# Reloading and splitting rows inside the last attention blocks, and a new tile order for the final aggregation, in a graph-attention kernel

## The chip, the cores and the metric

The kernel runs on one NeuronCore of a Trainium2 chip. The metric is the device time of one execution in microseconds, as the median over executions; less is better.

## What is computed

Input are node features `x` (4096 x 128), a dense 0/1 adjacency matrix `adj` (4096 x 4096), and the weights of a two-layer graph attention and of one graph convolution. Everything is float32.

```python
def _gat_layer(h, adj, W, b):                      # twice
    att = h @ h.T / sqrt(128)
    A = softmax(where(adj > 0, att, -9e15), axis=1)
    A = A * 0.5;  A[d, d] += 0.5                   # d: the diagonal
    nf1 = sum(adj[:, 0] != 0)
    A[:nf1] = identity rows                        # rows that don't attend
    return relu(A @ (h @ W.T + b))

h = relu(layernorm(x));  x1 = x + _gat_layer(_gat_layer(h, adj, W0, b0), adj, W1, b1)
z = relu(layernorm(x1))
a_hat = adj + eye;  dinv = a_hat.sum(1) ** -0.5
out = x1 + (dinv[:, None] * a_hat * dinv[None, :]) @ z @ Wg.T + bg
```

## The kernel before

**Sizes and names.** Nodes come in `NJ` = 32 tiles of 128 and in `NB` = 8 blocks of `BW` = 512. A block has `RT` = 4 tiles. Every float32 operand of a large product is split into a rounded high part and a low remainder (`high`, `low`, 128 x 4096 each), and `product3` (L852) makes high x high, high x low and low x high, so one product costs three matmuls.

**Attention** (`attention` on each engine: L439 ACT, L718 DVE, L939 PE). For each of 8 blocks of rows there are `UNITS` = 16 units, each with two tiles of columns. A unit goes through four engines: PE makes its scores into one half of the PSUM tile `pS` (`scores`, L915: six matmuls of 512 columns, called "a score unit" below), ACT takes the exponential into `prob` (L445), DVE multiplies it by the adjacency bits (L727), and PE multiplies the result by `feat` (`mix`, L919: sixteen matmuls of 129 columns, accumulated in `pAcc` over the block). PE makes the scores of unit g+1 ahead of the mix of unit g. Behind each block ACT copies `pAcc` out (`keep_acc`, L419) and DVE finishes the block in small steps that lie inside the next block's units (`epilogue`, L589; in layer 1 also `norms`, `low_of_h1`; in layer 2 `residual`, `statistics`, `add_self_loops`, `means`, `variances`, `scales`, `shifts`, `normal`, which make x1 and `z`).

**First seam, between the two attentions.** The rows that layer 1 produces overwrite `high` and `low`, which its own scores still read, so blocks 0 to 6 wait in DRAM (`hiT_dram`, `loT_dram`). SP reloads them, fourteen transfers of 256 KB, once the last score unit is done (L277 to L282). PE then makes `feat` of layer 2, eight groups of twelve matmuls of 128 columns (`make_feat`, L864), into the four halves of `pS`; DVE adds the bias and moves each group out (`keep_feat`, L534). Between groups 2 and 3 PE turns the last block's rows (`turn_h1`, L932) and ACT and DVE split them (`high_of_h1`, L431, `low_of_h1`, L632). DVE finds the largest norm, PE turns it, and DVE decides whether the scores are safe without a row maximum (`range_known`, L753). Each engine reads that flag and branches (`second_attention`, L229): here the plain side is taken, and its end jumps over the code of the guarded side.

**Second seam and the aggregation.** After the second attention the rows of `z` are split into `z_high` (`high_of_z`, ACT, L470) and `z_low` (`low_of_z`, DVE, L794), which lie where `high` and `low` were. The adjacency bytes are widened to 32 bits, one tile of 128 x 512 at a time, into a ring of `SLOTS` = 4 buffers `adj_wide`, by ACT or DVE (`widen`, L475 and L801; `wide_on_act`, L221, says which: ACT has every fourth tile in block 0 and every second tile later). PE makes two matmuls of 512 columns per tile (L1001, L1002), 32 tiles for each of 8 blocks. Then `keep_agg` (ACT, L481), `project` (PE, L981, product with Wg) and `finish` (DVE, L807) end the block, and SP stores it. The last block's epilogue of layer 2 runs on DVE among the first widenings. POOL adds the last bias to all of x1 in eight operations (L365) once x1 and `bg_all` have been loaded; the load of `bg_all` is issued when the last `z` is made (L303).

What sets the order is the program text of each engine: each queue runs in order, and semaphores join them.

## Time and profile before

| | us |
|---|---|
| median of 3 executions | 1043.73 |
| lowest, highest | 1043.66, 1049.9 |
| the profiled execution, its own time | 1044.5 |
| its span, first to last instruction | 1042.7 |
| busy in it: PE, DVE, ACT, POOL | 999.7, 520.0, 500.9, 52.2 |
| mean granted TensorE clock, as a share of full speed | 0.983 |

A row of the timeline has the start in microseconds from the start of the span, the duration, engine, line, operation, output <- inputs and count; in brackets stands how long the engine was idle before it, and what ended that. Matmul ends are modelled and overlap the next start, so distances between starts are used for their pace.

### The profile page before, as it was taken

The page shows a single profiled execution, that of the slowest core. Times are in us where ns is not written, and L with a number is a line of the kernel's source. Part 1 is how long each engine was busy: PE and PEld are TensorE (multiplying, and loading weights), DVE is VectorE, ACT ScalarE, POOL GpSimd, SP SyncE. Part 2 cuts the span into 40 slices and gives each one's busy share as a digit, 9 for nine tenths or more (in the row PEclk, how much of TensorE's full clock was granted, in tenths as well). Part 3 has the DMA queues.
Part 4 walks back from the last instruction along what each step waited for, and adds up shares of the span by engine and source line. Part 5 has one row for each costly group of instructions (what it writes and reads, how often), then busy time and mean ns, then how long its engine had stood idle before and what let it go on. Part 6 is the DMA issues. An engine that isn't in the chain of part 4 may idle for free.

```text
span 1042.7 us, 15596 instructions
## 1 busy us (share of the span) xinstructions
PE 999.7 (96%) x6486; PEld 899.4 (86%) x6486; DVE 520.0 (50%) x887; ACT 500.9 (48%) x690; POOL 52.2 (5%) x42
## 2 busy tenths in 40 slices
PE   2899999999999999999999999999999999789998
PEld 2789999999999999988999999999999999558886
DVE  5643535353545454543445455555555454674443
ACT  3366666666666666621333333333333333346665
POOL 1120000000000000004200000000000000040000
PEclk9999999999999999996999999999999999899999
DMA  7378788998888888740000000000000000200000
GB/s 205 101 197 197 208 227 206 220 209 221 208 220 219 214 216 210 188 146 14 1 1 11 11 11 11 11 12 11 14 15 14 11 11 12 93 14 11 21 21 21
DMA packets 100876, 103.21 MB, mean 99 GB/s; under 512 B 72768, under 2 KB 79680, under 8 KB 100672
## 3 DMA queue, kind: packets, MB, share of 16 engines
q1 hardware_dynamic: 97888, 99.71, 36.9%
q10 hardware_dynamic: 2832, 2.43, 0.8%
q8 instruction: 53, 0.87, 0.4%
q14 instruction: 23, 0.19, 0.1%
q0 software_dynamic: 80, 0.02, 0.0%
HBM read 77.48 MB, written 7.86 MB: 82 GB/s over the span
## 4 chain that ended last, share of the span: by engine, by line
PE 92%; DVE 5%; DMA 1%; ACTq 1%; ACT 1%; issue 1%; SPq 0%; DVEq 0%
PE pAcc L926 43%; PE pS L855 12%; PE pS L853 12%; PE pS L854 12%; PE pAcc L1001 5%; PE pAcc L1002 5%; DVE adj_wide L805 1%; PE pMisc L985 1%; DMA w_in<-in_L_gnn_W_dram 1%; DVE h_in L523 1%; DVE prob L727 1%; ACTq L374 1%; DMA low<-loT_scratch 1%; ACT prob L445 0%; PE pTurn L936 0%
## 5 line engine op out<-in xcount | busy, mean ns | idle before, releaser
L727 DVE TENSOR_TENSOR prob<-prob,adjT 128x1024 f32<-128x1024 f32 x256 | 315.5, 1232 | 424.7 <-ACT prob L445 424.0
L926 PEld LDWEIGHTS pAcc<-feat,prob 128*128 128x128 f32 x4096 | 495.9, 192 | 25.8 <-DVE prob L727 5.5
L926 PE MATMUL pAcc<-feat,prob 128*128 128x129 f32 x4096 | 499.3, 275 | 3.8 <-DVE prob L727 3.6
L445 ACT ACTIVATE prob<-pS 128x1024 f32<-128x1024 f32 x256 | 261.9, 1023 | 416.5 <-PE pS L855 416.5
L853 PE MATMUL pS<-high 128*128 128x512 f32 x512 | 223.6, 437 | 2.7 <-issue 2.0
L855 PE MATMUL pS<-high,low 128*128 128x512 f32 x512 | 203.8, 398 | 0.0
L854 PE MATMUL pS<-low,high 128*128 128x512 f32 x512 | 200.4, 391 | 0.0
L384 ACT ACTIVATE nat<-chunk 128x1024 uint8<-128x1024 f32 x128 | 134.4, 1050 | 2.4 <-DMA adjT<-nat 2.2
L855 PEld LDWEIGHTS pS<-high,low 128*128 128x128 f32 x512 | 96.6, 189 | 22.2
L1001 PE MATMUL pAcc<-adj_wide,z_high 128*128 128x512 f32 x256 | 105.5, 412 | 9.1 <-DVE adj_wide L805 6.5
L853 PEld LDWEIGHTS pS<-high 128*128 128x128 f32 x512 | 97.7, 191 | 14.2 <-issue 3.2
L854 PEld LDWEIGHTS pS<-low,high 128*128 128x128 f32 x512 | 97.9, 191 | 12.0
L1002 PE MATMUL pAcc<-adj_wide,z_low 128*128 128x512 f32 x256 | 103.0, 402 | 0.0
L479 ACT ACTIVATE adj_wide<-adjT 128x512 fp32r<-128x512 uint8 x120 | 75.1, 631 | 54.3 <-PE pAcc L1002 54.3
L805 DVE CAST adj_wide<-adjT 128x512 fp32r<-128x512 uint8 x136 | 65.4, 490 | 58.8 <-PE pAcc L1002 56.0
L1001 PEld LDWEIGHTS pAcc<-adj_wide,z_high 128*128 128x128 f32 x256 | 49.2, 192 | 27.3 <-DVE adj_wide L805 12.8
L1002 PEld LDWEIGHTS pAcc<-adj_wide,z_low 128*128 128x128 f32 x256 | 49.4, 193 | 10.4
L341 POOL TENSOR_TENSOR rstd<-var_eps,minus_half 128x4 f32<-128x4 f32 x8 | 8.3, 1035 | 395.8 <-DVE var_eps L657 395.8
L356 POOL TENSOR_TENSOR dinv<-deg,minus_half 128x32 f32<-128x32 f32 x1 | 5.5, 5463 | 423.9 <-DVE deg L757 423.9
L384 ACT ACTIVATION_READ_ACCUMULATOR nat<-chunk 128x1 f32 x128 | 24.7, 193 | 0.0
L335 POOL TENSOR_TENSOR mixed<-mixed,feat 128x516 f32<-128x516 f32 x12 | 20.8, 1737 | 0.9
L610 DVE SCALAR_TENSOR_TENSOR mixed<-mixed,share,feat 128x128 f32<-128x128 f32 x64 | 18.2, 348 | 0.1
(92 smaller groups left out, 359.1 us busy)
## 6 DMA issues: line engine op xcount, KB each, us to landing
chunk<-in_adj_dram SPq DMA_DIRECT2D x128, 512.0 KB, 4.3
x_in<-in_x_dram ACTq DMA_DIRECT2D x4, 512.0 KB, 11.8
adjT<-nat SPq DMA_TRANSPOSE x128, 3.2
x_block<-in_x_dram SPq DMA_DIRECT2D x8, 256.0 KB, 2.8
x_scratch<-x_block SPq DMA_DIRECT2D x8, 256.0 KB, 2.0
x<-x_scratch SPq DMA_DIRECT2D x1, 2048.0 KB, 7.8
out_dram<-res SPq DMA_DIRECT2D x8, 256.0 KB, 2.1
hiT_scratch<-highT SPq DMA_DIRECT2D x7, 256.0 KB, 5.0
```

The costliest lines, as they stand in the source:

```text
L335: nc.gpsimd.tensor_tensor(feat_total[:, :, :], before, feat[:, RT * grp:RT * (grp + 1), :], ALU.add)\
L384: nc.scalar.activation(nat[:, k % NATS, :], chunk[:, k % CHUNKS, :], ACT.Copy, accum_out=deg_part[:, t, c:c + 1]).then_inc(cast_done, 1)
L445: nc.scalar.activation(prob[:, u % 2, :, :], pS[:, u % 2, :, :], ACT.Exp, scale=SCALE).then_inc(exp_ready[L], 1)
L479: nc.scalar.activation(adj_wide[:, t % SLOTS, :], adj_tile(b, t), ACT.Copy).then_inc(wide_by_act, 1)
L727: nc.vector.tensor_tensor(pr, pr, adj_unit(b, u), ALU.mult).then_inc(prob_ready[L], 1)
L805: nc.vector.tensor_copy(adj_wide[:, t % SLOTS, :], adj_tile(b, t)).then_inc(wide_by_dve, 1)
L853: nc.tensor.matmul(dst, a_high, b_high, start=True, stop=False)
L854: nc.tensor.matmul(dst, a_high, b_low, start=False, stop=False)
L855: return nc.tensor.matmul(dst, a_low, b_high, start=False, stop=True)
L926: mm = nc.tensor.matmul(pAcc[:, t // 2, (t % 2) * W:(t % 2 + 1) * W], prob[:, buf, h, t * P:(t + 1) * P], feat[:, 2 * u + h, :], start=(fi ...
L1001: nc.tensor.matmul(pAcc[:, b % 2, :], z_high[:, t, :], adj_wide[:, t % SLOTS, :], start=(t == 0), stop=False)
L1002: nc.tensor.matmul(pAcc[:, b % 2, :], z_low[:, t, :], adj_wide[:, t % SLOTS, :], start=False, stop=(t == NJ - 1)).then_inc(adj_used, 1)
```

## The change

**First seam.** SP may reload block b of the rows as soon as the last block's scores have passed those tiles, instead of after the last score unit. The eight groups of `make_feat` now go to `pMisc`, `pTurn` and the two halves of `pAcc` instead of `pS`, and wait for the bank's last reader by a rule of their own. So `pS` is free, and PE makes the first two score units of the second attention there: unit 0 between groups 1 and 2, unit 1 between groups 5 and 6. On DVE the first four epilogue steps now stand ahead of `keep_feat(1, 0)`, and the safety flag ahead of the last two `keep_feat`.

**Second seam.** `high_of_z` and `low_of_z` of groups 0 to 6 move into the last block of the second attention (`split_at`: after units 3, 5, ... 15). `adj_wide` moves from the place of `prob` to that of `z` tiles 8 to 23. The aggregation takes the tiles in the order `AGG`: tiles 0 to 27 of block 0, tiles 0 to 27 of block 1, then the last four tiles of both, then blocks 2 to 7 as before. For the first 28 tiles ACT widens two of three, afterwards every second. The accumulators move to `pS`. The epilogue of the last block is spread on DVE over its widenings among the first 24 tiles.

**End.** `keep_agg`, `project`, `finish` and the store of the last block are done in two halves.

```diff
-        adj_wide, _, _ = place("adj_wide", [P, SLOTS, BW], F32R, offset=prob_at)
+        adj_wide, _, _ = place("adj_wide", [P, SLOTS, BW], F32R, offset=z_at + 2 * RT * P * 4)
...
+        KEEP, PROJECT, FINISH = 11, 16, 22
...
+            return pAcc[:, grp % 2, :] if L == 0 else (pMisc[:, :], pTurn[:, :], pMisc[:, :], pAcc[:, 0, :])[grp] if grp < 4 else pAcc[:, 1 - grp % 2, :]
...
+        LATE = NJ - RT
+        AGG = [(b, t) for b in range(2) for t in range(LATE)] + [(b, t) for b in range(2) for t in range(LATE, NJ)]
+        AGG += [(b, t) for b in range(2, NB) for t in range(NJ)]
...
+        def wide_on_act(k):
+            return k % 3 != 2 if k < LATE else k % 2 == 1
...
+        def split_at(u):
+            return u // 2 - 1 if u % 2 == 1 and u >= 3 else None
...
-            sp.wait_ge(scores_ready[0], NB * UNITS)
-            sp.wait_ge(h1_stored, 32 * (NB - 1))
             for b in range(NB - 1):
                 cols = slice(b * BW, (b + 1) * BW)
+                sp.wait_ge(scores_ready[0], (NB - 1) * UNITS + (RT // 2) * (b + 1))
+                sp.wait_ge(h1_stored, 32 * (NB - 1))
...
+                        if L == 1 and b == NB - 1 and split_at(u) is not None:
+                            high_of_z(split_at(u))
...
+            def widen(k):
+                b, t = AGG[k]
...
+                if k < SLOTS:
+                    act.wait_ge(z_low_ready, GROUPS - 2)
+                wait(act, adj_used, k - SLOTS + 1)
...
+            for k in range(2):
+                if wide_on_act(k):
+                    widen(k)
+            keep_acc(1, NB - 1)
+            for k in range(2, NB * NJ):
...
+                if (b, t) == (1, 8):
+                    high_of_z(GROUPS - 1)
...
+            keep_agg(NB - 1, 0)
+            keep_agg(NB - 1, 1)
...
+            for step in range(4):
+                epilogue(0, last, step)
             keep_feat(1, 0)
-            for step in range(3):
-                epilogue(0, last, step)
-            epilogue(0, last, 3)
             epilogue(0, last, 4)
-            keep_feat(1, 1)
             norms(last, 0)
             norms(last, 1)
+            keep_feat(1, 1)
...
+                if k == 2:
+                    for step in range(3):
+                        epilogue(1, last, step)
+                elif k == 5:
+                    epilogue(1, last, 3)
+                elif k == 8:
+                    epilogue(1, last, 4)
+                    residual(last)
...
+                elif k == 23:
+                    scales(last)
+                    shifts(last)
+                    normal(last)
+                elif (b, t) == (1, 10):
                     low_of_z(GROUPS - 1)
...
+            finish(NB - 1, range(0, RT // 2))
+            finish(NB - 1, range(RT // 2, RT))
...
+                    if grp == 3:
+                        pe.wait_ge(acc_kept[0], NB)
+                    wait(pe, feat_ready[1], grp - 1)
...
+            def first_scores(g):
+                pe.wait_ge(h1_loaded[0], 32)
+                unit_scores(0, g).then_inc(early_scores, 1)
...
-                        if g + 1 < NB * UNITS:
+                        if g + 1 < NB * UNITS and (L == 0 or g > 0):
                             scores(L, g + 1)
...
+            make_feat(1, 0)
+            make_feat(1, 1)
             pe.wait_ge(exp_ready[0], NB * UNITS)
-            for grp in range(3):
-                make_feat(1, grp)
+            first_scores(0)
+            make_feat(1, 2)
+            make_feat(1, 3)
             turn_h1(NB - 1)
-            for grp in range(3, GROUPS):
-                make_feat(1, grp)
+            make_feat(1, 4)
+            make_feat(1, 5)
+            first_scores(1)
...
+            make_feat(1, 6)
+            make_feat(1, 7)
```

On PE, around the branch into the second attention, before: the last product of group 7, the turned norm, the flag's load and the branch, and then the first score unit.

```order
L855 MATMUL pS<-W1T_high,low 128x128
L977 MATMUL pMisc<-ident,largest 1x128
L231 TENSOR_LOAD all_safe
L231 ISA x2
L232 COMPARE_AND_BRANCH
L853 MATMUL pS<-high 128x512
L854 MATMUL pS<-low,high 128x512
L855 MATMUL pS<-high,low 128x512
```

The same place after the change, where the last product of group 7 goes to `pAcc`, and L985 is the mix of unit 0.

```order
L903 MATMUL pAcc<-W1T_low,high 128x128
L904 MATMUL pAcc<-W1T_high,low 128x128
L252 TENSOR_LOAD all_safe
L252 ISA x2
L253 COMPARE_AND_BRANCH
L985 MATMUL pAcc<-feat,prob 128x129 x8
L902 MATMUL pS<-high 128x512
```

No score unit stands between the branch and the first mix any more; the second of the two that left stands, after the change, between groups 5 and 6 and ahead of the turned norm:

```order
L904 MATMUL pAcc<-W1T_high,low 128x128
L902 MATMUL pS<-high 128x512
L903 MATMUL pS<-low,high 128x512
L904 MATMUL pS<-high,low 128x512
L902 MATMUL pS<-high 128x512
L903 MATMUL pS<-low,high 128x512
L904 MATMUL pS<-high,low 128x512
L1044 MATMUL pMisc<-ident,largest 1x128
L902 MATMUL pAcc<-W1T_high,high 128x128
```

Groups 6 and 7 now lie between the turned norm, from which the flag is made, and the branch.

On ACT, behind the jump at the end of the second attention, before (L428 is `keep_acc`, L473 `high_of_z`, L479 `widen`):

```order
L234 UNCONDITIONAL_BRANCH
L428 ACTIVATE mixed<-pAcc 128x516
L473 ACTIVATE z_high<-z 128x512 x3
L479 ACTIVATE adj_wide<-adjT 128x512
L473 ACTIVATE z_high<-z 128x512
L479 ACTIVATE adj_wide<-adjT 128x512
L473 ACTIVATE z_high<-z 128x512
```

The same place after the change (L515 is `widen`, L454 `keep_acc`, L469 `high_of_z`, L521 `keep_agg`):

```order
L255 UNCONDITIONAL_BRANCH
L515 ACTIVATE adj_wide<-adjT 128x512 x2
L454 ACTIVATE mixed<-pAcc 128x516
L515 ACTIVATE adj_wide<-adjT 128x512 x21
L469 ACTIVATE z_high<-z 128x512
L515 ACTIVATE adj_wide<-adjT 128x512 x15
L521 ACTIVATE aggT<-pS 128x512
```

Seven of the eight splits have left this stretch, and two widenings stand ahead of `keep_acc`.

## Rows read from the trace of the kernel before

**Rows 1.** The page's chain that ended last: shares of the span by engine.
```profile
PE 92%; DVE 5%; DMA 1%; ACTq 1%; ACT 1%; issue 1%; SPq 0%; DVEq 0%
```

**Rows 2.** Stages: us, busy us (x) of PE, PEld, DVE, ACT, POOL; PEclk, DMA share, GB/s.
```profile
465.00:488.90 23.90, 21.87 (x94) 20.56 (x93) 9.43 (x20) 1.62 (x2) 5.30 (x1) 0.50 0.23 84
...
898.50:908.80 10.30, 7.89 (x19) 4.97 (x18) 8.88 (x29) 2.37 (x5) 1.22 (x1) 0.50 0.54 197
...
915.30:927.00 11.70, 8.01 (x27) 4.09 (x27) 11.70 (x10) 3.44 (x7) 11.24 (x8) 1.00 0.01 1
```

**Rows 3.** Timeline of the first seam, around the first two groups.
```profile
461.35 0.60 ACT L428 ACTIVATE mixed<-pAcc 128x516 f32<-128x516 f32 x1 [3.40 <-PE pAcc L926]
...
463.32 0.69 DVE L598 TENSOR_TENSOR mixed<-mixed,tiny_row 128x516 f32<-128x516 f32 x1
...
464.00 0.33 PE L853 MATMUL pS<-W1T_high,high 128*128 128x128 f32 x1 [1.40 <-DMA low<-loT_scratch]
...
465.62 0.69 DVE L616 SCALAR_TENSOR_TENSOR mixed<-mixed,keeps 128x512 f32<-128x512 f32 x1
```

**Rows 4.** Timeline of the first seam, groups 3 to 7 and the second attention's start.
```profile
468.98 0.46 PE L853 MATMUL pS<-W1T_high,high 128*128 128x128 f32 x1
...
481.61 0.41 PE L855 MATMUL pS<-W1T_high,low 128*128 128x128 f32 x1
...
482.06 0.69 DVE L537 TENSOR_TENSOR feat<-pS,bias 128x512 f32<-128x512 f32 x1 [1.87 <-PE pS L855]
...
484.26 0.79 PE L853 MATMUL pS<-high 128*128 128x512 f32 x1 [2.03 <-issue]
...
488.28 1.23 DVE L727 TENSOR_TENSOR prob<-prob,adjT 128x1024 f32<-128x1024 f32 x1 [4.76 <-ACT prob L445]
...
489.56 2.05 PE L926 MATMUL pAcc<-feat,prob 128*128 128x129 f32 x16
...
491.37 0.48 PE L853 MATMUL pS<-high 128*128 128x512 f32 x1
```

**Rows 5.** Waits of the DMA queue's engine: us in total, times, longest.
```profile
SPq L281 <- PE pS L855: 12.7, 1, 12.7
```

**Rows 6.** Lines of the flag, the branch and the wait behind it: ns min/median/max, first and last start.
```profile
L231 DVEq SEQ_ASSERT  x1: 35/35/35, 484.2 to 484.2; - x1
...
L232 PEldq COMPARE_BRANCH  x2: 88/1704/3321, 484.1 to 893.4; - x2
...
L803 DVEq EVENT_SEMAPHORE  x1: 21/21/21, 894.9 to 894.9; - x1
```

**Rows 7.** Timeline of the second seam.
```profile
893.29 2.05 PE L926 MATMUL pAcc<-feat,prob 128*128 128x129 f32 x16 [0.59 <-DVE prob L727]
...
897.84 0.47 PE L1001 MATMUL pAcc<-adj_wide,z_high 128*128 128x512 f32 x1 [2.49 <-DVE z_low L797]
```

**Rows 8.** Groups of instructions by line: widenings on ACT.
```profile
L479 ACT ACTIVATE adj_wide<-adjT 128x512 fp32r<-128x512 uint8 x120 | 75.1, 631 | 54.3 <-PE pAcc L1002 54.3
```

**Rows 9.** Timeline of POOL's bias additions and of DVE beside them.
```profile
911.99 0.33 SPq L304 DMA_DIRECT2D bg_all<-in_L_gnn_b_dram  x1
...
914.91 11.63 POOL L365 TENSOR_TENSOR x<-x,bg_all 128x512 f32<-128x512 f32 x8 [9.38 <-DMA bg_all<-in_L_gnn_b_dram]
...
915.33 11.83 DVE L805 CAST adj_wide<-adjT 128x512 fp32r<-128x512 uint8 x9
```

**Rows 10.** Timeline of the aggregation's steady part, first and last matmul, and of the end.
```profile
930.58 0.48 PE L1001 MATMUL pAcc<-adj_wide,z_high 128*128 128x512 f32 x1
...
1036.65 0.40 PE L1002 MATMUL pAcc<-adj_wide,z_low 128*128 128x512 f32 x1
...
1037.09 0.60 ACT L484 ACTIVATE aggT<-pAcc 128x512 f32<-128x512 f32 x1 [1.17 <-PE pAcc L1002]
...
1037.74 1.16 PE L985 MATMUL pMisc<-WgT,aggT 128*128 128x128 f32 x8 [0.69 <-ACT aggT L484]
...
1038.94 1.13 DVE L813 SCALAR_TENSOR_TENSOR res<-pMisc,dinv,x 128x128 f32<-128x128 f32 x4 [3.68 <-PE pMisc L985]
```

More of the change, by code:

```diff
@@ new lines, in widen, with keep_agg @@
+                wait(act, adj_used, k - SLOTS + 1)
+                nc.scalar.activation(adj_wide[:, k % SLOTS, :], adj_tile(b, t), ACT.Copy).then_inc(wide_by_act, 1)
+            def keep_agg(b, half=None):
+                act.wait_ge(adj_used, agg_done(b))
+                wait(act, res_made, b)
+                cols = slice(0, BW) if half is None else slice(half * BW // 2, (half + 1) * BW // 2)
+                nc.scalar.activation(aggT[:, cols], agg_bank(b)[:, cols], ACT.Copy).then_inc(agg_kept, 1)
@@ L731, in attention @@
                             (first_epilogue_at if L == 0 else second_epilogue_at)(b - 1, u)
+                        if L == 1 and b == NB - 1 and split_at(u) is not None:
+                            low_of_z(split_at(u))
             attention(0)
@@ L790, in guarded @@
                             second_epilogue_at(b, u)
+                for grp in range(GROUPS - 1):
+                    low_of_z(grp)
             second_attention(dve, lambda: attention(1), guarded)
-            def low_of_z(grp):
-                dve.wait_ge(z_high_ready, grp + 1)
-                tiles = slice(RT * grp, RT * (grp + 1))
-                nc.vector.scalar_tensor_tensor(out=z_low[:, tiles, :], in0=z[:, tiles, :], scalar=0.0,
-                                               in1=z_high[:, tiles, :].bitcast(F32), op0=ALU.max,
-                                               op1=ALU.subtract).then_inc(z_low_ready, 1)
@@ L809, in finish @@
+            def finish(b, tiles=range(RT)):
+                dve.wait_ge(res_made, b + 1 + (b == NB - 1 and tiles[0] > 0))
                 dve.wait_ge(x1_biased, NB)
                 wait(dve, res_stored[b % 2], 16 * (b // 2))
-                for t in range(RT):
+                for t in tiles:
                     row = b * RT + t
                     last = nc.vector.scalar_tensor_tensor(
-                        out=res[:, b % 2, t, :], in0=pMisc[:, t * P:(t + 1) * P], scalar=dinv[:, row:row + 1],
+                        out=res[:, b % 2, t, :], in0=project_bank(b, t)[:, t * P:(t + 1) * P], scalar=dinv[:, row:row + 1],
@@ L815, in finish @@
                         in1=x1[:, row, :], op0=ALU.mult, op1=ALU.add)
                 last.then_inc(res_ready, 1)
-            dve.wait_ge(prob_used[1], NB * UNITS)
-            for t in range(SLOTS - 1):
-                widen(0, t)
-            for step in range(5):
-                epilogue(1, last, step)
-                if step in (0, 3):
-                    low_of_z(step // 3)
-            residual(last)
-            add_self_loops(last)
-            for t in range(NJ):
-                if t >= SLOTS - 1 and not wide_on_act(0, t):
-                    widen(0, t)
-                if t % RT == 1 and 2 <= t // RT + 2 < GROUPS - 1:
-                    low_of_z(t // RT + 2)
-                if t == 4:
+            for k in range(NB * NJ):
+                b, t = AGG[k]
+                if not wide_on_act(k):
+                    widen(k)
+                if k == 2:
[6 more added lines that the diff above has]
+                    residual(last)
+                elif k == 11:
@@ L939, in attention @@
             def attention(L):
-                scores(L, 0)
+                if L == 0:
+                    scores(L, 0)
                 for b in range(NB):
@@ L1006, in _ @@
-            project(NB - 1)
+            pe.wait_ge(exp_ready[1], NB * UNITS)
+            for k, (b, t) in enumerate(AGG):
+                by_act, by_dve = wide_before(k)
+                if wide_on_act(k):
+                    pe.wait_ge(wide_by_act, by_act + 1)
+                else:
+                    pe.wait_ge(wide_by_dve, by_dve + 1)
+                if b == 0 and t % RT == 0:
+                    pe.wait_ge(z_low_ready, t // RT + 1)
+                if t == 0:
+                    wait(pe, agg_kept, b - 1)
+                nc.tensor.matmul(agg_bank(b), z_high[:, t, :], adj_wide[:, k % SLOTS, :], start=(t == 0), stop=False)
+                nc.tensor.matmul(agg_bank(b), z_low[:, t, :], adj_wide[:, k % SLOTS, :], start=False,
+                                 stop=(t == NJ - 1)).then_inc(adj_used, 1)
+                if b == 2 and t == PROJECT_FIRST:
+                    project(0)
+                if b > 1 and t == PROJECT:
+                    project(b - 1)
@@ L1010 @@
+            project(NB - 1, range(0, RT // 2))
+            project(NB - 1, range(RT // 2, RT))
 _INS = ['x', 'adj', 'L0_gnn_W0', 'L0_gnn_b0', 'L0_gnn_W1', 'L0_gnn_b1', 'L1_gnn_W', 'L1_gnn_b']
```

150 lines of the change are left out of this document (74 added, 76 removed).

## The prediction

> **What bounds the kernel now.** I read the page's chain first: 92% of it is PE [rows 1]. So time can only come from stretches in which PE waits or runs slowly, and the next view to read is the table of stages. Two stretches stand out by their granted clock, 0.50 (1.2 of 2.4 GHz): 23.9 us between the attentions and 10.3 us at the start of the aggregation; a third, 915.3 to 927.0, has PE busy 8.0 of 11.7 us [rows 2]. Then the timeline of each says what PE waited for. At the first seam it is the reload (1.40 us), later the branch and the way through ACT and DVE: from the last product of group 7 (481.61) to the first mix (489.56) 8 us pass, with two score units in them [rows 3, 4]. At the second seam PE ends the last mix at 895.34 and starts the first tile at 897.84 [rows 7]. From 930.58 on the aggregation runs without a wait: 216 tiles to 1037.05 are 0.493 us each, with a project per block in them [rows 10].
>
> **First seam, step by step.** SP had waited 12.7 us for the last score unit and for nothing else at the end, so the rows were already stored [rows 5]. The reload can start 12.7 us earlier, lies under the last block's units, and the 1.40 us go. What is late next is DVE. Group 0 ended at 462.6 (464.00 less the wait); group 1, score unit 0 and group 2 follow with 1.3, 1.4 and 1.3 us at the full clock (estimates: half of the pace at half speed, which is 12.63 us for 59 products from 468.98 to 481.61, 0.214 each or 2.57 a group [rows 4]), to 466.6. DVE starts its epilogue when ACT's copy ends, 461.95, and needs 2.3 us for steps 0 to 3 (463.32 to 465.62) and 0.69 for `keep_feat(0)`: 464.95, before PE asks [rows 3, 4]. But group 3 waits for `keep_feat(1)`, which has step 4 and two norms ahead of it, four operations of 0.69: 467.7. PE idles 1.1 us there. Group 5 waits again, for `keep_feat(3)`, behind the split of the turned rows (ACT 0.60, DVE twice 0.69): about 1.0 us.
>
> At the full clock the rest is: groups 3 and 4 with the turn 3.05 us, idle 1.0, group 5 1.3, unit 1 1.4, norm 0.2, groups 6 and 7 2.6, to 477.3. The flag is known before, so ACT makes the first exponential beside groups 6 and 7. The path goes through DVE: `keep_feat(7)` 1.0 us after the last product (0.3 + 0.69), then the degree and the branch, at most 1.49 us (482.75 to the check's end at 484.24, which has the flag in it too [rows 4, 6]; I take 1.3), then the multiplication, 1.23. First mix at 480.9, 8.7 us earlier than 489.56.
>
> At half speed from group 3 on it is 467.75 + five groups 12.85 + unit 1 2.65 + turn and norm 1.1 + 3.65 behind group 7 = 488.0: 1.6 us earlier. If the dense unit 1 brings the clock back, groups 6 and 7 cost 2.6 less: 4.2 us earlier.
>
> Which? Before, the clock fell at 465.0 after PE had idled 1.40 us among 128-column products, and stayed down although PE was busy for 21.9 of 23.9 us; it rose only behind two units of 512-column scores, 4.6 us after 484.26 [rows 2 to 4]. Now the groups again have two idle spells of 1 us, so I expect it to fall again, and unit 1 to bring it back. The Trainium skill (TensorE: Matmul & The Clock Gate, "What's actually happening") has the slow clock as the default, which activity releases; by that alone the busy groups would keep the full clock, and the time would be that of the first rival. The trace disagrees for products of 128 columns and agrees for score units.
>
> A new cost stands behind this. PE now has nothing to do between group 7 and the first mix, some 3.6 us, and no score unit behind the branch to warm it. No row shows that wait. From below it costs nothing; from above the clock is low for a whole unit, which at 3.18 us each ((893.29 - 489.56) / 127 [rows 4, 7]) is 3.2 lost. Nearest is the 4.6 us that the score units took, half of which is lost: 2.3. First seam: 4.2 - 2.3 = **1.9 us**; ends -0.8 (1.6 - 2.4) and 8.7.
>
> **Second seam.** The splits in the last block are covered: an odd unit adds 0.6 us to ACT's 1.0 and 0.69 to DVE, whose fullest unit (1.23 + three of 0.69) is 3.3 us against 3.18, made up within the next unit. What remains is the jump over the guarded code: PE's branch stood at 893.4 for 3.32 us, and DVE reached its next wait at 894.9 [rows 6]. It is not removed. So PE starts at 896.7 instead of 897.84, not at 895.34 where the mix ends, although z and the first widened tiles are ready. The idle spell is 1.4 us; I take the clock to stay up, since before it was 2.5 us; if it falls, the 2.3 us of above are lost again, and at most half of the 10.3 us that it was down there before [rows 2], 5.
>
> Pace of a tile without project: 106.47 us less 6 x 0.8, over 216: 0.47 [rows 10]. The first 28 tiles need ACT for two of three: 2 x 0.63 = 1.26 us against PE's 1.41 [rows 8], so PE sets the pace, and the epilogue fits in DVE's free two thirds. 896.7 + 28 x 0.47 = 909.9. Before, PE lost time here to the clock and to DVE, which did three of four widenings and the epilogue.
>
> Then POOL's additions come. The last z is made behind tile 23, about 908.3; the bias row needs 2.92 us from issue to POOL's start (911.99 to 914.91), so POOL runs from 911.2 to 922.8. Beside it a widening takes 11.83 / 9 = 1.31 us [rows 9], and DVE has every second tile there. Eight widenings fit beside `low_of_z(7)`: 16 tiles in 11.6 us, where PE could do 25. At 922.8 PE has done 28 + 2.7 + 16 = 46.7 tiles. The other 209.3 at 0.493 are 103.2, one project more and one wait at tile 64 (its bank is copied out just then) 1.3: end at 1027.3 against 1037.05, **9.7 us**. Ends: 4.7 with the clock down, 13 if POOL costs nothing (25 tiles).
>
> The Trainium skill (SBUF — State Buffer, "SBUF: two separate sides") adds that DVE operations with two inputs in SBUF wait for a whole POOL instruction too. By that `low_of_z(7)` takes 11.63 / 8 = 1.45 instead of 0.69 and the sum is 0.8 us smaller. No row here shows that operation beside POOL.
>
> **End.** Copy, product, DVE and store stand one behind the other: 1037.09, 1037.74, 1038.94, then 1.13 [rows 10]. In halves the second half of the first two lies under the first half of the next: the copy's second 0.3 and the product's 0.6 leave the path, about 0.2 comes back for a second store. Ends 0.2 and 1.2; taken **0.8**.
>
> **Sum.** 1.9 + 9.7 + 0.8 = 12.4. The profiled execution took 1044.5 (its span 1042.7 and 1.8 around it), so 1032.1; it was 0.8 above the median shown: **1031.3 us**.
>
> **Rivals.** *The clock stays up at the first seam* (28%): 8.7 - 2.4 = 6.3 there, 1026.9. For it: the 1.40 us reload wait goes, and a score unit stands among the first groups. Against: the idle spells on DVE.
> *The clock falls at both seams and unit 1 doesn't lift it* (16%): -0.8 + 9.7 - 2.3 + 0.8 = 7.4, so 1036.3.
> *Slower* (4%): the half clock carries on into the second attention, since no score unit stands ahead of the first mix and half its matmuls are 129 columns wide. A unit would take up to 6 us, 2.9 more; from five units on (14 us) the gain is gone, and a whole block of 16 costs 46: 1077. For it: 23.9 us at half clock in a busy stretch [rows 2]. Against: the rise at 488.9 behind scores.
> *It does not do what it says*, that the reload can't start early for lack of stored rows, is excluded by the 12.7 us [rows 5].
>
> **How the numbers follow.** The forecast's case has 52%; its own range is 1029 to 1034 (lower end: nothing lost in the wait; upper: no lift by unit 1). The range over all, 1025 to 1037, takes in the first two rivals. A measurement of this kernel tells about 1% from no change, 1033.3 here. Faster by more: 0.42 of the forecast's case, 0.28, 0.02 of the second rival: 0.72. Slower by more: 0.04. Within: 0.24.
>
> **What would show it.** Right: the reload landing before the last mix of layer 1 ends; the first mix at 484 to 486 and a stretch of granted clock 0.5 that begins near group 3, ends with unit 1 and comes again at the first mix; the first tile at 896.7 on the old axis, that is 3.3 us behind PE's jump; 28 tiles in 13 to 14 us; widenings on DVE of 1.3 us beside POOL. Wrong: a full clock throughout the first seam, tiles of more than 0.5 us before POOL starts, units of over 3.3 us in the last attention block, or a second attention that runs its first block at half clock.

## The result and the profile after

Four executions of the changed kernel took 1026.99, 1027.12, 1031.42 and 1031.45 us (median 1029.27), those of the kernel before 1044.07 in the median; the ratio is 0.9846, with an interval from 0.9813 to 0.9879: faster by 1.5%. The four times stand in two pairs 4.4 us apart, which the experiments explain. The profiled execution is one of the upper pair, 1031.42 us with a span of 1029.6.

The chain is as it was, nearly all of it TensorE [rows 1]:

```profile
PE 93%; DVE 4%; ACTq 1%; ACT 1%; DMA 1%; issue 1%; DVEq 0%
```

The stages after, with the columns of [rows 2] (us; busy us and count of PE, PEld, DVE, ACT, POOL; granted clock; DMA share; GB/s):

```profile
461.00:468.20 7.20, 6.16 (x50) 5.78 (x49) 6.04 (x14) 0.60 (x1) 0.00 (x0) 1.00 0.00 0
468.20:478.40 10.20, 10.20 (x44) 9.41 (x44) 2.67 (x4) 0.60 (x1) 0.00 (x0) 0.50 0.01 2
478.40:485.30 6.90, 3.65 (x32) 3.51 (x32) 4.34 (x8) 1.94 (x2) 2.91 (x1) 0.99 0.12 40
485.30:488.70 3.40, 3.40 (x15) 3.11 (x14) 0.20 (x1) 0.00 (x0) 3.40 (x2) 0.51 0.00 0
893.60:908.00 14.40, 14.38 (x62) 11.61 (x63) 10.34 (x38) 10.62 (x19) 1.01 (x1) 1.00 0.47 171
908.00:915.30 7.30, 5.16 (x21) 3.36 (x20) 6.42 (x6) 4.17 (x7) 6.36 (x5) 1.00 0.00 1
915.30:918.80 3.50, 3.50 (x9) 2.68 (x9) 3.46 (x3) 0.65 (x2) 3.50 (x3) 0.51 0.00 0
```

Where [rows 2] had 23.9 us at half clock between the attentions there are 10.2 and 3.4; the 10.3 us at the start of the aggregation are gone, and its first 14.40 us are full; but a stretch at half clock stands at 915.3, where none was.

The first seam's timeline, to hold against [rows 3, 4] (start, length, engine, line, operation, count, idle time before and what ended it):

```profile
444.04 0.33 SPq L302 DMA_DIRECT2D high<-hiT_scratch  x1
...
467.55 0.30 PE L902 MATMUL pAcc<-W1T_high,high 128*128 128x128 f32 x1 [1.04 <-DVE feat L577]
...
481.21 0.69 DVE L577 TENSOR_TENSOR feat<-pAcc,bias 128x512 f32<-128x512 f32 x1 [0.65 <-PE pAcc L904]
481.82 0.27 DVE L805 TENSOR_REDUCE deg<-deg_part 128x32 f32<-128x128 f32 x1
...
483.14 2.36 DVE L774 TENSOR_TENSOR prob<-prob,adjT 128x1024 f32<-128x1024 f32 x2 [0.83 <-issue]
484.42 3.09 PE L985 MATMUL pAcc<-feat,prob 128*128 128x129 f32 x16 [3.25 <-DVE prob L774]
489.32 1.95 PE L985 MATMUL pAcc<-feat,prob 128*128 128x129 f32 x16
```

The reload is issued from 444.04 on and nobody waits for it. PE idles 1.04 us ahead of group 3, the clock falls 0.6 us later and comes back at 478.40, as unit 1 ends. PE then waits 3.25 us for the first mix; that takes 3.09 us in place of 2.05, and the second starts at 489.32. Against [rows 4] the first mix is 5.14 us earlier; the last mix of this attention, 890.03 against 893.29 [rows 7], is 3.26 earlier, so 1.88 was lost again between them; the experiments show that the half clock at the first mix took it. (0.16 of both distances lies ahead of the seam: the last mix of the first attention starts at 459.10 here and at 459.26 before.)

The second seam, with the branch of each engine (ns min/median/max, first and last start):

```profile
L253 ACTq COMPARE_BRANCH  x2: 38/44/49, 479.8 to 887.8; - x2
L253 PEldq COMPARE_BRANCH  x2: 88/1716/3345, 482.8 to 890.1; - x2
L253 DVEq COMPARE_BRANCH  x2: 51/53/55, 483.0 to 889.3; - x2
```

```profile
890.03 2.05 PE L985 MATMUL pAcc<-feat,prob 128*128 128x129 f32 x16 [0.59 <-DVE prob L774]
...
892.25 0.43 DVE L854 CAST adj_wide<-adjT 128x512 fp32r<-128x512 uint8 x1 [1.67 <-issue]
...
893.62 0.47 PE L1069 MATMUL pS<-adj_wide,z_high 128*128 128x512 f32 x1 [1.53 <-ACT adj_wide L515]
```

```profile
908.94 7.25 POOL L391 TENSOR_TENSOR x<-x,bg_all 128x512 f32<-128x512 f32 x5 [7.89 <-DMA bg_all<-in_L_gnn_b_dram]
...
911.88 1.77 DVE L761 SCALAR_TENSOR_TENSOR z_low<-z,z_high 128x512 fp32r<-128x512 f32 x1
...
913.57 2.90 DVE L854 CAST adj_wide<-adjT 128x512 fp32r<-128x512 uint8 x2
915.11 0.64 PE L1069 MATMUL pS<-adj_wide,z_high 128*128 128x512 f32 x1 [1.91 <-DVE adj_wide L854]
```

PE's jump still takes 3.3 us, and the row puts the wait of 1.53 down to a widening that had ended by 890.3: it is the jump. The additions run from 908.94, DVE falls behind beside them, PE waits 1.91 us, and the clock falls there.

### The profile page after: what moved, and what is told of

Same layout as the page of the kernel before. It is cut to its first block, busy times and chain, and to the rows that moved or that the text cites. A ratio compares the mean times of both kernels' runs of the same rounds, so it can differ in the third digit from the quotient of the medians.

```text
span 1029.6 us, 15620 instructions
## 1 busy us (share of the span) xinstructions
PE 991.6 (96%) x6486; PEld 895.2 (87%) x6486; DVE 515.0 (50%) x874; ACT 507.3 (49%) x704; POOL 51.9 (5%) x42
## 4 chain that ended last, share of the span: by engine, by line
PE 93%; DVE 4%; ACTq 1%; ACT 1%; DMA 1%; issue 1%; DVEq 0%
PE pAcc L985 44%; PE pS L904 12%; PE pS L902 11%; PE pS L903 11%; PE pS L1069 6%; PE pS L1070 6%; DVE prob L774 1%; DMA w_in<-in_L_gnn_W_dram 1%; PE pAcc L902 1%; PE pAcc L904 1%; PE pMisc L1054 1%; PE pAcc L903 1%; DVE adj_wide L854 1%; DVE h_in L563 1%; ACTq L400 1%
## 5 line engine op out<-in xcount | busy, mean ns | idle before, releaser
L985 PEld LDWEIGHTS pAcc<-feat,prob 128*128 128x128 f32 x4096 | 496.8, 192 | 29.0 <-DVE prob L774 8.6
L985 PE MATMUL pAcc<-feat,prob 128*128 128x129 f32 x4096 | 500.3, 275 | 7.2 <-DVE prob L774 7.2
L1069 PE MATMUL pS<-adj_wide,z_high 128*128 128x512 f32 x256 | 103.2, 403 | 4.2 <-DVE adj_wide L854 2.1
L515 ACT ACTIVATE adj_wide<-adjT 128x512 fp32r<-128x512 uint8 x133 | 83.0, 630 | 46.3 <-PE pS L1070 46.2
L1070 PE MATMUL pS<-adj_wide,z_low 128*128 128x512 f32 x256 | 102.2, 399 | 0.0
L854 DVE CAST adj_wide<-adjT 128x512 fp32r<-128x512 uint8 x123 | 59.3, 484 | 57.9 <-PE pS L1070 55.7
L1069 PEld LDWEIGHTS pS<-adj_wide,z_high 128*128 128x128 f32 x256 | 48.6, 190 | 17.8 <-DVE adj_wide L854 4.9
L1070 PEld LDWEIGHTS pS<-adj_wide,z_low 128*128 128x128 f32 x256 | 48.7, 190 | 11.3
```

Of the source, the lines that this page charges most:

```text
L515: nc.scalar.activation(adj_wide[:, k % SLOTS, :], adj_tile(b, t), ACT.Copy).then_inc(wide_by_act, 1)
L854: nc.vector.tensor_copy(adj_wide[:, k % SLOTS, :], adj_tile(b, t)).then_inc(wide_by_dve, 1)
L985: mm = nc.tensor.matmul(pAcc[:, t // 2, (t % 2) * W:(t % 2 + 1) * W], prob[:, buf, h, t * P:(t + 1) * P], feat[:, 2 * u + h, :], start=(fi ...
L1069: nc.tensor.matmul(agg_bank(b), z_high[:, t, :], adj_wide[:, k % SLOTS, :], start=(t == 0), stop=False)
L1070: nc.tensor.matmul(agg_bank(b), z_low[:, t, :], adj_wide[:, k % SLOTS, :], start=False, stop=(t == NJ - 1)).then_inc(adj_used, 1)
```

## The experiments

Eleven kernels ran, with five rounds each. The times of one kernel spread over 6 to 14 us, so the stages of the profiled executions say more than medians. They are differences of starts in the timelines, in us, with the span's end to 0.01 us: A, last mix of the first attention to first mix of the second; B, to its last mix; C, to the first tile of the aggregation; D, to the end of the span.

```
              A       B       C      D
before        30.30   403.73  4.55  144.85
after         25.32   405.61  3.59  135.98
again         21.49   405.64  3.76  135.89
seam1_only    21.48   405.62  4.54  144.54
seam2_only    30.18   403.72  4.11  137.61
unit1_last    20.06   403.72  3.88  137.43
keep_early    19.27   405.30  3.99  137.50
no_pool_bias  21.47   405.63  3.69  131.17
pool_spread   25.32   405.63  4.12  133.70
no_guard      20.67   403.65  1.81  136.04
pe_other      23.27   406.52  1.81  136.63
best_spread   16.90   403.70  3.73  132.14
best_pe       20.13   405.73  1.80  132.51
```

Each row is one execution. The medians of the runs with one edit to the changed kernel (1028.70 for unit1_last, 1030.86 for keep_early, 1030.76 for pool_spread, 1029.71 for no_guard, 1032.86 for pe_other) lie about the changed kernel's own two, 1029.27 and 1032.67; what one of these edits is worth rests on the stages of its one profile.

**again.** No edit.

> The changed kernel, unchanged. Theory (its times differ only by whether TensorE's clock falls at the products of group 3): two bunches of times again, near 1031.4 and 1027.0 us, nothing between; a profiled execution near 1031.4 has a granted clock of 0.5 from about 468 to 478 us, one near 1027 has not, and is the same after 490 us. Rival (the two bunches come from another place, the additions of the bias or the attentions): both have the same granted clock from 461 to 478 us.

Seven executions: 1027.26; 1031.56 to 1032.67 (three); 1033.02 to 1033.42 (three). The profiled one is the 1027.26:

```profile
461.00:468.20 7.20, 6.16 (x50) 5.77 (x48) 6.05 (x14) 0.36 (x1) 0.00 (x0) 1.00 0.00 0
468.20:478.40 10.20, 7.90 (x64) 7.29 (x62) 4.75 (x10) 2.54 (x3) 0.28 (x1) 1.00 0.01 2
481.00:484.40 3.40, 3.40 (x15) 3.11 (x15) 0.23 (x1) 0.00 (x0) 3.40 (x2) 0.50 0.00 0
```

The clock stays up through group 3, although PE idles 1.04 us there as in the other profile, and A is 3.83 shorter: that parts the two pairs. "Nothing between" was wrong: two of the last three, 1033.02 and 1033.35, have a mean clock as high as the fastest (0.995 and 0.997, against 0.997) and are some 6 us longer. The next run shows where such a third bunch comes from. The 1033.42 is not of it: its mean clock is 0.986, the lowest of the seven, and no profile says where it was down.

**seam1_only and seam2_only.** The kernel before with the edits of one seam each. The core of the first (reload, units 0 and 1, order of the groups):

```
+                sp.wait_ge(scores_ready[0], (NB - 1) * UNITS + (RT // 2) * (b + 1))
...
+            make_feat(1, 0)
+            make_feat(1, 1)
             pe.wait_ge(exp_ready[0], NB * UNITS)
+            first_scores(0)
```

and of the second (splits in the last block, tiles of the last rows late, stores in halves):

```
+                        if L == 1 and b == NB - 1 and split_at(u) is not None:
+                            low_of_z(split_at(u))
...
+        AGG = [(b, t) for b in range(2) for t in range(LATE)] + [(b, t) for b in range(2) for t in range(LATE, NJ)]
```

> The kernel before with the edits of the first seam alone. Theory (the parts add up): 3.3 us faster than before where the clock falls at group 3 (about 1040.8 us), 7.7 us where it does not (about 1036.4); last mix starts at 890.0 against 893.3 us. Rival (the first seam gains nothing by itself, the kernel is 12 to 17 us faster by its later edits): within 1 us of before. Second rival (units 0 and 1 ahead of the branch carry the whole gain by lifting the clock): always 7 us or more.

> The kernel before with the edits of the second seam and of the end alone. Theory (the parts add up): the second seam 8.75 us and the end 1.1 us, so 9.8 us faster, about 1034.2 us; a fall of the clock in the additions of the bias as in the changed kernel. Rival (the two seams depend on each other, by the clock or by DVE and POOL): 6 us or less, or 12 us or more. First seam as before: first mix at 489.6 us, half clock from 465 to 489 us.

seam1_only took 1036.5 and 1037.1 us twice, 1040.8 to 1041.7 five times, 1042.5 to 1043.0 four times and 1046.7 once (ratio 0.9954, 0.9928 to 0.9981). The first two bunches are the two cases of the theory, 7 and 3 us under before's 1044.07. Its profiled execution is a 1042.7, with a full clock at the seam, and it shows the third bunch: in the first layer's products and first score units, which no edit touches, PE did 61 matmuls in a stretch in which "again" did 94.

```profile
40.60:56.70 16.10, 15.55 (x61) 14.04 (x60) 5.64 (x12) 4.81 (x8) 4.96 (x4) 1.00 0.30 81
```

```profile
40.60:56.70 16.10, 12.96 (x94) 11.77 (x94) 8.31 (x14) 8.81 (x14) 9.52 (x6) 1.00 0.49 128
```

(The first row is seam1_only, the second "again". The clock column reads 1.00 in both, but the trace's records of the granted clock begin only at 56.7 and at 40.6, and matmuls before that run at the pace of the half clock.) The last mix of the first attention then starts at 464.64 against 458.66, 6.0 us later. The stretch lies ahead of all that the change touches. The kernel before has a bunch 6 us up too (1049.4 to 1051.4 beside 1043.5 to 1045.1), probably the same, though none of those has a profile. And 8 of its 42 executions beside the experiments had a mean clock of 0.992 to 0.995 in place of 0.982 to 0.985; seven took 1040.9 to 1042.1 us and one 1035.7. So the clock sometimes stays up longer in the kernel before too, no profile shows where, and between the fastest executions of both kernels the gain is 8.7 us, not 13.

seam2_only took 1033.5 to 1041.2, 1036.35 in the median (0.9917, 0.9886 to 0.9948), 9.0 to 10.6 us under before's 1044.07 in four of nine executions. C and D of its profile sum to 7.68 less than before's, and to 2.15 more than after's: 0.52 is in C, and 1.5 goes with a clock that fell at 897.7, 0.8 us behind the first tile (the first 28 tiles take 14.68 us, 13.15 in after's profile). But for that the parts add up: A and B of seam1_only sum to those of "again" within 0.1.

**unit1_last.**

```
             make_feat(1, 5)
-            first_scores(1)
             pe.wait_ge(norm_top, 1)
...
             make_feat(1, 7)
+            first_scores(1)
             pe.wait_ge(feat_ready[1], GROUPS)
```

> The changed kernel with unit 1 of the scores behind the products of group 7. Theory (the wait of 3.25 us before the first mix drops the clock and costs 2.1 us; any dense work in it keeps the clock up, and the products of groups 6 and 7 have room to run at half clock): products end at 481.1, unit 1 runs from there to 484 or 485, the first mix starts within 1 us of 484.4 and no half clock follows it: 1 to 2 us faster than the changed kernel (about 1029.5 where the clock falls at group 3). Rival (unit 1's place among the products is what brings the clock back, and it is worth more than the wait costs): first mix at 487 us or later, 1 us or more slower than the changed kernel, about 1033 us.

```profile
478.66 2.05 PE L985 MATMUL pAcc<-feat,prob 128*128 128x129 f32 x16 [1.82 <-DVE prob L774]
```

The wait is 1.82 in place of 3.24 us, the first mix takes 2.05, and no half clock stands from 461 to 886. A and B are 3.35 less than in "again", more than expected, since groups 6 and 7 also end earlier. Three executions are at 1023.5 to 1025.5, under all of the changed kernel's; the others at 1031.9, 1032.2 and 1037.4, so the median, 1028.70, does not show the gain. The last has no profile, and the rival's case, groups at half clock with no dense work among them, may be what it shows: open.

**keep_early.**

```
-            norms(last, 0)
-            norms(last, 1)
             keep_feat(1, 1)
-            dve.wait_ge(epi_step[0], NB * EPI[0])
-            nc.vector.tensor_reduce(largest[:, :], norm[:, :], AX_X, ALU.max).then_inc(norm_top, 1)
+            norms(last, 0)
             keep_feat(1, 2)
+            norms(last, 1)
+            keep_feat(1, 3)
             low_of_h1(last)
+            dve.wait_ge(epi_step[0], NB * EPI[0])
+            nc.vector.tensor_reduce(largest[:, :], norm[:, :], AX_X, ALU.max).then_inc(norm_top, 1)
-            for grp in range(3, 6):
+            for grp in range(4, 6):
```

> The changed kernel with VectorE's order among the last products rearranged: the bias additions of groups 1, 2 and 3 each go ahead of the norms and of the split, so that no product of groups 3 to 5 waits for one. Theory (waits of TensorE among the 128-column products drop the clock, and whether they do is what parts the times by 4.3 us): the wait of 1.04 us before group 3 and the one before group 5 are gone, no half clock from 461 to 478 us in any execution, so no bunch near 1031.4; products end 2 us earlier and the first mix starts near 478.3: about 1025 us, the half clock after the first mix remains. Rival (the clock falls at 128-column products whatever waits between them): two bunches 4 us apart as before, the upper near 1030.

PE has no wait among the products any more, the clock is full up to 483.6, and A is 2.2 less than in "again". But the first mix, behind 3.25 us of wait, brings the half clock again:

```profile
483.72 3.64 PE L986 MATMUL pAcc<-feat,prob 128*128 128x129 f32 x16 [3.25 <-DVE prob L774]
```

```profile
483.63:487.05 3.42, 3.33 (x15) 3.33 (x16) 1.17 (x2) 0.00 (x0) 3.42 (x1) 0.50 0.00 0
```

In the whole stretch at half clock PE ran nothing but this mix; the next score unit starts at 487.11, when the clock was back.

The six times are 1024.9, 1027.2, 1030.7, 1031.0, 1032.1 and 1032.3. The 1031.0 has a mean clock of 0.984, as low as before's 0.983: there the clock was down for long although those waits had been taken out, and no profile says where. The theory holds for the profile, not for every execution.

**no_pool_bias and pool_spread.** The first cuts the addition to one element:

```
-                nc.gpsimd.tensor_tensor(rows, rows, bg_all[:, :].rearrange("p (a d) -> p a d", a=1).broadcast_to([P, RT, P]),
+                nc.gpsimd.tensor_tensor(rows[:, 0, 0:1], rows[:, 0, 0:1], bg_all[:, 0:1],
```

the second spaces the eight out:

```
+                pool.wait_ge(adj_used, 2 * NJ + NJ // 2 * b - 24)
...
-                dve.wait_ge(x1_biased, NB)
+                dve.wait_ge(x1_biased, b + 1)
```

> The changed kernel with GpSimd's eight additions of the last bias cut to one element of each partition each, so that the output lacks that bias in the rest. Theory (the additions hold VectorE's widenings back, which makes TensorE wait 1.9 us and drops its clock for 3.4 us): low_of_z of the last rows back to about 0.7 us, no wait of TensorE over 0.5 us between 906 and 920 us and no half clock there: 3.5 to 4 us faster than the changed kernel in the same state (about 1023.3 where it takes 1027.1, 1027.7 where it takes 1031.5). Rival (the wait has another cause, VectorE's own pieces of the last rows' statistics between the widenings): within 1 us of the changed kernel.

> The changed kernel with GpSimd's eight additions of the last bias each held back until a given tile of the aggregation, half a block apart, in place of one after another. Theory (one addition delays VectorE by 1 to 1.4 us, which four widened tiles of 0.467 us cover; only eight in a row use that up): no wait of TensorE over 0.5 us by the additions, no half clock between 910 and 925 us, 3 to 4 us faster than the changed kernel in the same state, as much as with the additions cut away. Rival (each addition costs TensorE its own wait wherever it stands): eight waits of 0.3 to 1 us, within 1 us of the changed kernel or slower.

DVE's widenings beside the additions, in the changed kernel, in no_pool_bias and in pool_spread (count, busy us, mean ns, idle):

```profile
L854 DVE CAST adj_wide<-adjT 128x512 fp32r<-128x512 uint8 x10 | 11.0, 1129 | 1.6 <-PE pS L1070 1.5
```

```profile
L854 DVE CAST adj_wide<-adjT 128x512 fp32r<-128x512 uint8 x15 | 6.4, 427 | 7.1 <-PE pS L1070 7.1
L761 DVE SCALAR_TENSOR_TENSOR z_low<-z,z_high 128x512 fp32r<-128x512 f32 x1 | 0.7, 682 | 0.0
```

```profile
L855 DVE CAST adj_wide<-adjT 128x512 fp32r<-128x512 uint8 x15 | 7.1, 481 | 6.2 <-PE pS L1071 6.2
L392 POOL TENSOR_TENSOR x<-x,bg_all 128x512 f32<-128x512 f32 x8 | 10.3, 1289 | 59.9 <-PE pS L1071 59.9
```

Without the additions a widening takes 427 ns in place of 1129 and `low_of_z(7)` 0.68 in place of 1.77; PE has no wait and no half clock there, and D is 4.72 less than in "again". Spread out, they do as much work and cost no wait over 0.4 us; D is 2.19 less, and 3.7 less but for the 1.5 that a clock fall at 894.8, right behind the first tile, takes (the first 28 tiles take 14.69 us, 13.15 in the changed kernel; PE waits 2.07 us for the first of them, 1.53 there). The rival of a wait for each addition falls. Their whole times, 1022.1 to 1030.0 and 1028.4 to 1035.3, mix the bunches; among executions with the mean clock of after's profile (0.991) pool_spread's lowest is 1028.4 against 1031.4.

The half clock beside the additions costs next to nothing. From the start of the 29th tile to that of the 57th, in the changed kernel, in pe_other (below), where the clock stayed up behind the same wait, and in no_pool_bias:

```profile
906.77:924.64 17.87, 15.58 (x58) 11.29 (x57) 14.31 (x16) 9.25 (x15) 11.52 (x8) 0.90 0.01 4
```

```profile
912.36 0.50 PE L1078 MATMUL pS<-adj_wide,z_high 128*128 128x512 f32 x1 [1.90 <-DVE adj_wide L863]
903.78:921.92 18.14, 14.92 (x57) 9.96 (x56) 14.62 (x16) 9.25 (x15) 11.55 (x8) 1.00 0.03 9
```

```profile
908.43:921.50 13.07, 13.07 (x57) 10.51 (x56) 6.51 (x16) 9.26 (x15) 1.39 (x8) 1.00 0.03 8
```

With a full clock the stretch is 18.14 us, with 3.4 us of half clock 17.87: PE waits for VectorE's widenings either way, and it is these that the additions hold back.

**no_guard and pe_other.** The first drops the branch. The second swaps the sides, on TensorE alone:

```
+            with eng.If(safe == 0):
+                guarded()
+            with eng.Else():
+                plain()
```

> The changed kernel without the guarded side and its branch: every engine goes straight into the plain second attention (what the guard is there for, scores out of the safe range, is left out). Theory (TensorE's jump over the guarded code, 3.3 us after the last mix, is what the first tile of the aggregation waits for): first tile 2.05 us or little more after the last mix starts, in place of 3.6 us, and the first mix of the second attention up to 0.8 us earlier: 1.5 to 2.5 us faster than the changed kernel in the same state. Rival (widened tiles of the last block are late anyway, by ScalarE and VectorE): first tile 3 us or more after the last mix, at most 0.8 us faster.

> The changed kernel with TensorE's two sides of the branch in the other order: guarded code first, plain code behind it, so that its jump comes before the first mix and none comes after the last; ScalarE, VectorE and GpSimd as they were. Theory (TensorE's jump of 3.3 us is what the first tile waits for; before the first mix it waits 3.2 us for VectorE anyway, which covers a jump): first tile within 2.3 us of the last mix's start in place of 3.6 to 3.8, first mix no later than 0.5 us: 1 to 1.7 us faster than the changed kernel in the same state (about 1025.5 and 1030). Rival (the price of a jump is the loading of code, and moves to wherever plain code begins: the first mix comes 2 to 3 us later): no gain, or 1 us slower.

Without the branch the first tile follows the last mix at once, C 1.81 in place of 3.76, and DVE's wait for "issue" is gone:

```profile
883.20 2.05 PE L980 MATMUL pAcc<-feat,prob 128*128 128x129 f32 x16 [0.59 <-DVE prob L769]
883.67 0.42 DVE L849 CAST adj_wide<-adjT 128x512 fp32r<-128x512 uint8 x1
885.01 0.48 PE L1064 MATMUL pS<-adj_wide,z_high 128*128 128x512 f32 x1
```

A is 0.82 less than in "again", with a wait of 2.41 us before the first mix, and the clock stays up behind it, 1.99 in B: 4.6 us over the four stages, more than the 1.5 to 2.5 expected, because the clock had not been counted in. pe_other shows where the jump goes (its branch row and first mix):

```profile
L262 PEldq COMPARE_BRANCH  x1: 3342/3342/3342, 478.5 to 478.5; - x1
```

```profile
481.93 3.81 PE L994 MATMUL pAcc<-feat,prob 128*128 128x129 f32 x16 [5.03 <-DVE prob L783]
```

It takes 3.34 us again, now from 478.5 to 481.84, and the first mix starts right behind it, 1.8 us later than DVE's multiplication allowed. Against "again" C is 1.95 less, A 1.78 more, B 0.88 and D 0.7 more: 1.5 us slower (1028.6 to 1038.1). The rival was right: the wait before the first mix covered half of the jump, and being longer it cost clock.

**best_spread and best_pe.** unit1_last, keep_early and pool_spread together, with the sum of degrees ahead of groups 6 and 7; then the same with pe_other.

```
             nc.vector.tensor_scalar(all_safe[:, :], top[:, :], SAFE_SCORE / SCALE, None, ALU.is_le).then_inc(range_known, 1)
+            dve.wait_ge(cast_done, LOADS)
+            nc.vector.tensor_reduce(deg[:, :], deg_part[:, :, :], AX_X, ALU.add).then_inc(deg_summed, 1)
...
             keep_feat(1, 6)
             keep_feat(1, 7)
```

> The changed kernel with the edits that the runs so far speak for, together: VectorE's additions of groups 1 to 3 ahead of the norms, unit 1 of the scores behind the products of group 7, the sum of degrees ahead of groups 6 and 7, and GpSimd's additions half a block apart. Theory (the gains are of different waits and add up: 3.4 us of unit 1 and the half clock at the first mix, 4.7 us of the additions, about 1.5 us of the waits among the products): about 1017.5 to 1019 us where the clock rises early in the first layer and stays up, 6 us more where it rises late. Rival (the gains overlap, and the clock falls again elsewhere, in the products that have no dense work among them): 1021 us or more in most executions.

> The run before it with TensorE's sides of the branch in the other order as well. Theory: another 1 to 1.7 us less, about 1016.5 to 1018 us in the same state, if the wait before the first mix still covers the jump; with unit 1 in that wait only some 1.8 us of it are left, so half of the jump may show and the gain be nothing. Rival (the jump is not covered any more): first mix 1.5 us later and the first tile 1.5 us earlier, no difference.

best_spread took 1016.5, 1017.1, 1019.2, 1019.3, 1023.0 and 1024.6: median 1019.23, ratio to before 0.9761 (0.972 to 0.9802), under the changed kernel too. PE waits 0.88 us before the first mix, and the clock is full in all stages of its profile, a late-rising one (1023.0):

```profile
461.00:481.50 20.50, 19.07 (x151) 17.78 (x149) 13.48 (x27) 4.06 (x5) 3.46 (x1) 1.00 0.08 25
481.50:885.20 403.70, 403.08 (x2796) 369.89 (x2796) 206.92 (x331) 137.90 (x143) 21.05 (x15) 1.00 0.03 11
889.00:919.80 30.80, 30.43 (x129) 23.80 (x129) 19.34 (x55) 22.45 (x38) 3.60 (x3) 1.00 0.22 80
```

best_pe is slower, 1022.8: A 3.2 and B 2.0 more, for 1.9 in C. With less wait before the first mix the jump (3.86 us there) is bare.

## Why the prediction was right, and where its sizes were off

**The direction and the place.** 1031.3 was forecast; the median is 1029.27, between the pairs, the profiled execution took 1031.42, and the first rival's 1026.9 is the other pair, 1027.0 and 1027.1. Forecast and first rival were not alternatives: they are two states of one program, and "again" shows that the granted clock at group 3 parts them. A chance given to each was really a share of executions. The sum of 12.4 came out as 13.1 in the profiled execution: 3.26 + 8.75 + 1.09. That the sum is so close is in part luck: the first seam was forecast 1.4 too small and the second 1.0 too large.

**First seam: 1.9 forecast, 3.26 measured.** The steps held: reload under the last block, 1.1 us of idle ahead of group 3 (1.04), a fall of the clock there, its rise as unit 1 ends, a second half clock at the first mix. The term mis-sized is the 4.2: the first mix came 5.14 earlier. Group 3 began at 467.55, not 467.75; its first five products still ran at the full clock, 0.5; and from the last product (at 481.0 done) to the first mix it was 3.4, not 3.65. At the full clock group 5 idled too, as forecast: 0.81 us in "again" for 1.0. The loss at the first mix was 2.3 forecast (2.4 in the ends and in the first rival) and 1.88 measured; the first rival's 6.3 came out as 6.9, by A and B of "again". That the wait causes it is shown by unit1_last, no_guard and best_spread: behind 1.82, 2.41 and 0.88 us of wait the mix ran at full clock and B was 403.7; behind 3.2 us and more, in eight profiles, it did not and B was 405.3 to 406.5.

**The rule on the clock.** In after's profile the clock fell at 468.2 and stayed down while PE, busy all the time, made products of 128 columns (to 475.47) and score unit 1; but in "again", keep_early and best_spread such products ran at full clock throughout. So my sentence that the trace disagrees for such products went too far: they did not raise the clock here, but they can keep it. What the Trainium skill (TensorE: Matmul & The Clock Gate, "What's actually happening") says of activity agrees with the second half and not with the first. That they never raise it would be wrong too: in eight profiles the records of a full clock begin at 40.6 to 41.8, when PE had made nothing but matmuls of 128 columns (the first score unit starts at 46.7 or later). In the other five the same products ran on at the half clock's pace to 50 us and more, and the records begin among the first score units or right behind them. And the first mix of keep_early was followed by the full clock without a score unit. So that unit 1 raised the clock rests on two profiles in which its end and the rise fall together (after's and pool_spread's); as a cause it is not shown.

**Second seam: 9.7 forecast, 8.75 measured.** The jump was right: first tile 3.59 us behind the last mix's start (3.41 forecast), its price shown by no_guard, 1.95. So were the first 28 tiles, 13.15 us or 0.47 each (0.47). The term mis-sized is that of POOL's additions: 9 tiles of 0.47, 4.2 us, against 4.7 measured by leaving them out, with two steps that failed. `low_of_z(7)` was taken at 0.69 and took 1.77. The Trainium skill's rule (SBUF — State Buffer, "SBUF: two separate sides"), weighed there and not taken, that such an operation waits until the POOL instruction under way ends, was right: the operation, begun at 911.88 inside a POOL addition that lasted to 913.10, ended 0.55 us behind that, and the 0.8 would have made the term 8.9. Nor was it so that no row of the trace before has this operation beside POOL:

```profile
914.73 0.69 DVE L797 SCALAR_TENSOR_TENSOR z_low<-z,z_high 128x512 fp32r<-128x512 f32 x1
914.91 1.67 POOL L365 TENSOR_TENSOR x<-x,bg_all 128x512 f32<-128x512 f32 x1 [9.38 <-DMA bg_all<-in_L_gnn_b_dram]
```

There it came first, took its 0.69, and POOL's addition was the long one, 1.67 against 1.45 to 1.47 for the others. And the wait was thought to be spread thin; it came as 1.91 us in one piece, and the clock fell for 3.4 us, at no cost that shows. Of the 0.95 that the forecast was too large, 0.5 is this term, 0.2 the first tile and some 0.3 the rest of the tiles. (The forecast's upper end, 13 if POOL costs nothing, is 13.9 by its own 9 tiles; without the additions it would be 8.75 + 4.7 = 13.5.)

**The clock behind the first tile.** I took it to stay up after the second seam's wait. It did in the profile, but fell there in four of the eight profiles with that wait (seam2_only, unit1_last, keep_early, pool_spread), at 1.5 us each, and in none of the three without a jump there. The four that fell are those with the longest jumps: PE's branch took 3.65 to 3.85 us and PE waited 1.83 to 2.07; in the four that stayed up it took 3.35 to 3.53 and PE waited 1.53 to 1.71. Why the same jump differs in length is open. The forecast rested on one of two outcomes there as well.

**End: 0.8 forecast, 1.09 measured** (5.65 to 4.56 us from the last tile's end to the end of the span).

**The other rivals.** The half clock did not carry into the second attention: it lasted 3.4 us. In pe_other, behind 5.03 us of wait, a stretch at half clock lasted 10 us, most of it the wait and the first unit, and B was 0.9 longer; far from the 46 us priced. That unit 1 fails to lift the clock was seen in no profile of a kernel that has it among the products.

**What stays open.** What decides, for one and the same program and the same 1.04 us of idle, whether the clock falls at group 3 (in two of the eight profiles of kernels that have it); what raises it again; and the executions whose mean clock is lower than any profile of their kernel (keep_early's 1031.0, the 1033.42 of "again").

## What to carry to other kernels

Price a wait of TensorE twice, by its length and by the clock behind it: here 3.2 us of wait cost 1.9 more, and the cure was not to shorten it but to move a dense piece of work, already there, into it. Work on an engine that nobody waits for can still be the bound by holding another engine up (a widening 1129 ns in place of 427); spaced out over the slack of the buffers it cost a fifth of what it cost in a row (1.0 us, D of best_spread less no_pool_bias, against 4.7). A jump over code is paid where it stands, ahead of the first mix as behind the last, so before moving it, look whether the wait at the new place is long enough to cover all of it.

## What was not expected of the hardware

The same program ran in bunches 4.4 and 6 us apart, by where TensorE's clock rose or fell: at group 3, and in the first layer's products, where the records of it begin at 40.6 to 41.8 us in eight profiles and at 55.9 to 57.0 in five. A taken branch of TensorE took 3.32 to 3.86 us wherever it stood, while the branch rows of ScalarE and VectorE read 38 to 55 ns; VectorE's price shows as 1.67 us of "issue" behind it, and ScalarE began its next widening within 1.3 us of its branch. The stretch at half clock at group 3 in one profile and its absence in the other stand behind the same idle of 1.04 us.
